# One transpose for four columns of maxima, and the first expert layer of seven sequences inside the attention

### What does this kernel compute?

```python
x = x + linear_attention(layernorm(x))       # layer 0, phi = elu + 1, 16 heads of 8
x = x + experts_choose_tokens(layernorm(x))  # layer 0, 8 experts of 32 hidden units, exact gelu
x = x + causal_attention(layernorm(x))       # layer 1, 16 heads of 64, low-rank keys and values
x = x + experts_and_shared(layernorm(x))     # layer 1, swiglu, 2 groups, top 2 of 8 experts

# experts_choose_tokens
route = masked_top2 / masked_top2.sum(axis=0) * Bx
_, seq_ids = top_k(route.transpose(2, 0, 1), Sx // 2)   # each expert takes half of a sequence's tokens
h = gelu(xg @ W1[e] + b1[e]); o = h @ W2[e] + b2[e]; scatter-add of o

# causal_attention
att = softmax(where(causal, q @ k.T * HEAD_SIZE ** -0.5, -inf)); y = (att @ v) @ w_out
```

### What was edited?

Three things change. The four columns of negated maxima (two heads, two halves of the tokens) stand 32 columns apart in a tile of zeros and are turned by one transpose into rows 0, 32, 64 and 96 of one 97x128 result, which ScalarE copies to row 0 of q_hi in four pieces. The first expert layer runs ahead of the attention for sequence 0 alone; for sequences 1 to 7 its three TensorE parts (spread of the choice, outputs, transposes) stand in steps of the attention and borrow bank 7 between the turned scores and the scores; the two parts of the next layer move to that same place. The first two products of the weights go ahead of the routes' transpose, and two keys-and-values products behind it; the subtraction on the raw weights (fold_out) goes into the chunk loop of the first stage. A dummy exponential stands behind the last gelu, and self32 and b2b have 128 rows of which those past 64 are zero.

```diff
-        self32 = sb("self32", [B * E, S])
+        self32 = sb("self32", [128, S])
-        negm = sb("negm", [128, 2, C, 2])
+        negm = sb("negm", [128, 2, C, 2, 32])
+        def next_slot(i):
+            b, r = i // NP, i % NP
+            if r == NP - 1 and b + 2 < B:
+                return "spread", b + 2
+            if r == 0 and 0 <= b < B - 1:
+                return "outputs", b + 1
+            if r == 4 and 0 <= b < B - 1:
+                return "turn", b + 1
+            if r in (2, 3) and 1 <= b < B:
+                return ("turn3", "logits3")[r - 2], b - 1
+            return None, None
 ...
-            chunks(pool, ((2, key_values), (2, cut_low)))
+            chunks(pool, ((2, key_values), (2, cut_low), (2, fold_out)))
 ...
+                if i % NP == 2 and i // NP < B - 1:
+                    root("s3", i // NP + 2, slice(C, 2 * C))
 ...
+            act.activation(warm[:], ones[0:1, 0:1], ACT.Exp)
 ...
-                act.copy(q_hi[0:1, k % RING], PS[0:1, 1, :].rearrange("p (h t) -> p h t", h=2)).then_inc(s["a_mc"], 1)
+                for c in range(C):
+                    for h in range(2):
+                        row = 32 * (2 * c + h)
+                        last = act.copy(q_hi[0:1, k % RING, h, 128 * c:128 * c + 128], PS[row:row + 1, 1, 0:128])
+                last.then_inc(s["a_mc"], 1)
 ...
-            a_steps(act, (next_layer, high_queries, exps, maxima, keep_values, beginning), last=NK)
+            a_steps(act, (high_queries, exps, slot, maxima, keep_values, beginning), last=NK)
 ...
-            short(v, ((0, choose), (2, apply_s3), (1, residual_s3), (1, moments_s3), (2, low_tokens)))
+            choose(0, 0)
+            residual_s3(0, 2)
+            moments_s3(0)
+            apply_s3(0)
+            low_tokens(0, 3)
 ...
+            def layers(i):
+                b, r = i // NP, i % NP
+                if r == 0 and 1 <= b < B:
+                    moments3(b - 1)
+                if r == 1 and 1 <= b < B:
+                    apply3(b - 1)
+                if r == 2 and b < B - 1:
+                    moments_s3(b + 1)
+                if r == 3 and 0 <= b < B - 1:
+                    apply_s3(b + 1)
 ...
-            a_steps(v, (low_queries, next_layer, row_max, add_heads, end_sequence, beginning), last=NK)
+            a_steps(v, (low_queries, row_max, slot, add_heads, layers, beginning), last=NK)
 ...
             hidden0(0)
             hidden0(1)
-            keys_values(2)
-            keys_values(3)
+            multiplied(0)
+            multiplied(1)
             pe.wait_ge(s["s2_rt"], 1)
 ...
-            for i in range(8):
-                multiplied(i)
-                if i < 6:
-                    hidden0(i + 2)
+            keys_values(2)
+            keys_values(3)
+            for i in range(2, 8):
+                hidden0(i)
+                multiplied(i)
 ...
-                for h in range(2):
-                    for c in range(C):
-                        o = S * h + 128 * c
-                        last = pe.transpose(PS[0:1, 1, o:o + 128], negm[:, k % 2, c, h:h + 1], ident[:])
-                last.then_inc(s["a_mT"], 1)
+                four = negm[:, k % 2].rearrange("p c h n -> p (c h n)")[:, 0:97]
+                pe.transpose(PS[0:97, 1, 0:128], four, ident[:]).then_inc(s["a_mT"], 1)
 ...
-                if i % NP == 2 and i // NP >= 1:
-                    pe.wait_ge(s["a3_hi"], i // NP)
-                    pe.wait_ge(s["a3_lo"], i // NP)
-                if i % NP == 3 and i // NP >= 1:
-                    pe.wait_ge(s["a3_lgs"], i // NP)
+                work, n = next_slot(i)
+                for name in {"spread": ("s3_hm",), "outputs": ("s3_res",), "turn": ("s3_hi", "s3_lo"),
+                             "turn3": ("a3_xs", "a3_hi", "a3_lo"), "logits3": ("a3_lgs",), None: ()}[work]:
+                    pe.wait_ge(s[name], n + 1)
 ...
-            a_steps(pe, (next_layer, project, scores_t, scores, attend, turn_max, values), last=NK)
+            a_steps(pe, (project, scores_t, slot, scores, attend, turn_max, values), last=NK)
```

More of the change, by code:

```diff
@@ L122, in build @@
         selb = sb("selb", [B * E, S], BF16)
-        self32 = sb("self32", [B * E, S])
+        self32 = sb("self32", [128, S])
         hs = early[:, 0:B * 2 * S].rearrange("p (b n t) -> p b n t", b=B, n=2)
         hm = mid[:, 0:4 * S].rearrange("p (r n t) -> p r n t", r=2, n=2)
-        b2b = mid[0:B * E, 4 * S:4 * S + B * D].rearrange("p (b d) -> p b d", b=B)
+        b2b = mid[:, 4 * S:4 * S + B * D].rearrange("p (b d) -> p b d", b=B)
         x2_hi, x2_lo = sb("x2_hi", [128, B, S], F32R), sb("x2_lo", [128, B, S], F32R)
@@ L133, in build @@
         wq_raw, wo_raw = (wraw[:, n, :].rearrange("p (k a) -> p k a", k=NP) for n in (2, 3))
+        warm = sb("warm", [1, 1])
         pT = sb("pT", [128, 2, 3 * S])
-        negm = sb("negm", [128, 2, C, 2])
+        negm = sb("negm", [128, 2, C, 2, 32])
         rden = sb("rden", [128, 2, 2, C, 1])
@@ L298, in _ @@
             pool.memset(xn2[:, :, 0:1], 1.0)
+            pool.memset(negm[:], 0.0)
+            pool.memset(self32[:], 0.0)
             pool.memset(neghalf[:], -0.5).then_inc(s["nh"], 1)
@@ L324, in cut_low, with fold_out @@
                 pool.tensor_tensor(wloc[:, k, :], wstage[:, c, :], whic[:, k, :].bitcast(F32), ALU.subtract).then_inc(s["w_split"], 1)
+            def fold_out(k, c, b):
+                if k != NT // 2:
+                    return
+                pool.wait_ge(s["ld_w2"], 16 * 5)
+                pool.tensor_copy(fold[:, 0:1], wdt[:, 0:1])
+                pool.tensor_copy(fold[:, 1:], wq_raw[:, :, 0]).then_inc(s["m_fold"], 1)
+                pool.wait_ge(s["m_fold"], 1)
+                pool.tensor_tensor(wdt[:], wdt[:], fold[:, 0:1].broadcast_to([128, D]), ALU.subtract)
+                pool.tensor_tensor(wq_raw, wq_raw, fold[:, 1:, None].broadcast_to([128, NP, D]), ALU.subtract).then_inc(s["m_fold"], 1)
             for part in range(2):
                 root("s1", 1 + part, PARTS[part])
-            chunks(pool, ((2, key_values), (2, cut_low)))
+            chunks(pool, ((2, key_values), (2, cut_low), (2, fold_out)))
             for part in range(2):
                 root("s1", 3 + part, PARTS[part])
[L332 to L337, removed]
             def made_low(i):
@@ L350, in _ @@
             pool.wait_ge(s["s3_h"], B)
-            pool.tensor_tensor(b2b, b2a[:, None, :].broadcast_to([B * E, B, D]), rows[:, :, None].broadcast_to([B * E, B, D]),
+            pool.memset(b2b, 0.0).then_inc(s["s3_b2"], 1)
+            pool.wait_ge(s["s3_b2"], 1)
+            pool.tensor_tensor(b2b[0:B * E], b2a[:, None, :].broadcast_to([B * E, B, D]), rows[:, :, None].broadcast_to([B * E, B, D]),
                                ALU.mult).then_inc(s["s3_b2"], 1)
@@ L356, in _ @@
             pool.memset(u129[:, :, :, :, D:D + 1], 1.0).then_inc(s["ones"], 1)
-            def root_s3(b, par, _):
-                root("s3", b + 1)
-            short(pool, ((1, root_s3),))
+            root("s3", 1, slice(C, 2 * C))
             def causal_zeros(i):
@@ L470, in _, with high_tokens @@
             gelu(1)
+            made_high(0)
+            made_high(1)
             keys_values(2)
             keys_values(3)
-            for i in range(8):
+            for i in range(2, 8):
+                gelu(i)
                 made_high(i)
-                if i < 6:
-                    gelu(i + 2)
-            def high_tokens(b, par, _):
+            act.activation(warm[:], ones[0:1, 0:1], ACT.Exp)
+            def high_tokens(b, bank):
                 act.wait_ge(s["s3_xT"], b + 1)
-                act.copy(x2_hi[:, b, :], PS[:, 3, 0:S]).then_inc(s["s3_hi"], 1)
-            short(act, ((2, high_tokens),))
+                act.copy(x2_hi[:, b, :], PS[:, bank, 0:S]).then_inc(s["s3_hi"], 1)
+            high_tokens(0, 3)
             act.wait_ge(s["ones"], 2)
@@ L536, in logits3, with slot @@
                 act.copy(gcb[:, b, :, 0:2], lg[:, :, 0:2]).then_inc(s["a3_lgs"], 1)
[L538 to L543, removed]
+            def slot(i):
+                work, b = next_slot(i)
+                if work == "turn":
+                    high_tokens(b, 7)
+                if work == "turn3":
+                    turned3(b)
+                if work == "logits3":
+                    logits3(b)
             def gate_exp(n, i):
@@ L603, in moments_all, with moments, normalised @@
                     v.tensor_scalar(veps[:, T], mv[:, T, 1], LN_EPS, None, ALU.add).then_inc(s["s1_va"], 1)
-            def moments(b, link, start, stage):
+            def moments(b, link, start, stage, at=0):
                 for c in range(C):
-                    last = v.bn_stats(stats[:, c, :], Xb[:, b, c, :])
+                    last = v.bn_stats(stats[:, at + c, :], Xb[:, b, c, :])
                 link(last, start, apart=True)
                 for c in range(C):
-                    last = v.bn_aggr(mv[:, c, :], stats[:, c, :])
```

(130 more changed lines are left out.)

### What does the profiler show before the change?

The page is one execution under the profiler, slowest core; times in us unless marked ns, Lnnn a source line. Parts: engine busy times, 40 slices in busy tenths (PEclk is TensorE's granted clock), DMA queues, the critical chain, the costliest instruction groups (busy, mean ns, idle before and its releaser), DMA issues.

```text
span 616.9 us, 10157 instructions
## 1 busy us (share of the span) xinstructions
PE 549.7 (89%) x3442; PEld 460.4 (75%) x3442; DVE 409.0 (66%) x1095; ACT 243.8 (40%) x476; POOL 175.2 (28%) x250
## 2 busy tenths in 40 slices
PE   1999976999859999999989989999999897879995
PEld 0555545776648988988979979889889787768984
DVE  4699986764835675665666656756656679577673
ACT  1233323543035555454545545445554542121220
POOL 2665643034201111111111111111211111335655
PEclk9999995758979999999999999999999999899998
DMA  6301000000000000000000000000000000000000
GB/s 172 139 22 26 23 8 0 2 0 1 0 2 1 0 1 2 1 1 1 2 2 1 1 1 1 2 1 2 1 1 2 2 1 0 2 9 18 9 17 17
DMA packets 7052, 7.58 MB, mean 12 GB/s; under 512 B 1888, under 2 KB 5920, under 8 KB 7008
## 3 DMA queue, kind: packets, MB, share of 16 engines
q1 hardware_dynamic: 7008, 7.01, 3.8%
HBM read 5.96 MB, written 1.05 MB: 11 GB/s over the span
## 4 chain that ended last, share of the span: by engine, by line
PE 59%; DVE 15%; issue 12%; POOL 10%; ACT 2%; DMA 1%; POOLq 0%; SPq 0%; DVEq 0%; ACTq 0%
PE PS L1225 12%; PE PS L248 8%; PE PS L249 8%; PE PS L250 8%; PE PS L1193 4%; PE PS L1178 4%; POOL mid L384 3%; POOL rstd L305 2%; PE PS L1043 2%; PE PS L1180 2%; PE PS L1094 2%; DVE X L810 2%; PE PS L1033 2%; PE PS L1073 2%; POOL mid L386 2%
## 5 line engine op out<-in xcount | busy, mean ns | idle before, releaser
L369 POOL TENSOR_SCALAR_AFFINE_SELECT pT<-pT 128x256 f32<-128x256 f32 x128 | 49.5, 411 | 267.3 <-ACT pT L503 267.3
L782 DVE TENSOR_TENSOR q_lo<-PS,q_hi 128x512 fp32r<-128x512 f32 x64 | 44.3, 692 | 82.7 <-ACT q_hi L494 82.7
L1225 PE MATMUL PS<-U,pT 128*128 128x129 f32 x768 | 96.3, 275 | 0.0
L1225 PEld LDWEIGHTS PS<-U,pT 128*128 128x128 f32 x768 | 91.5, 193 | 0.1
L810 DVE SCALAR_TENSOR_TENSOR X<-PS,rden,X 128x128 f32<-128x128 f32 x256 | 78.1, 347 | 4.5
L512 ACT CAST q_hi<-PS 1x512 fp32r<-1x512 f32 x64 | 36.9, 576 | 106.0 <-PE PS L1193 106.0
L503 ACT ACTIVATE pT<-PS 128x768 f32<-128x768 f32 x64 | 51.9, 811 | 28.7 <-PE PS L250 28.6
L793 DVE TENSOR_REDUCE negm<-PS 128x2 f32<-128x512 f32 x64 | 44.2, 690 | 18.9 <-PE PS L1180 18.4
L1178 PE MATMUL PS<-x_hi,q_hi 128*128 128x256 f32 (+1 forms) x256 | 44.8, 286 | 0.0
L248 PE MATMUL PS<-q_lo,x_hi 128*128 128x512 f32 (+1 forms) x128 | 43.2, 338 | 0.7 <-ACT q_hi L512 0.7
L249 PE MATMUL PS<-q_hi,x_lo 128*128 128x512 f32 (+1 forms) x128 | 43.1, 337 | 0.0
(11 more groups left out here) (201 smaller groups left out, 1249.3 us busy)
## 6 DMA issues: line engine op xcount, KB each, us to landing
U<-in_wraw SPq DMA_DIRECT2D x4, 512.0 KB, 5.4
wstage<-in_wcut SPq DMA_DIRECT2D x16, 104.0 KB, 2.0
X<-in_x SPq DMA_DIRECT2D x4, 256.0 KB, 3.9
out<-X SPq DMA_DIRECT2D x8, 128.0 KB, 1.9
expand<-in_c_expand SPq DMA_DIRECT2D x1, 256.0 KB, 3.8
wqkv<-in_wqkv SPq DMA_DIRECT2D x1, 192.0 KB, 3.3
w1a<-in_w SPq DMA_DIRECT2D x1, 128.0 KB, 2.6
w2a<-in_w SPq DMA_DIRECT2D x1, 128.0 KB, 2.3
```

Of the source, the lines that this page charges most:

```text
L369: last = pool.affine_select(out=blk, in_=blk, compare_op=ALU.is_ge, fill=0.0, base=0, pattern=[[0, 2], [1, 128]], channel_multiplier=-1)
L782: v.tensor_tensor(q_lo[:, k % RING], PS[:, 0, :].rearrange("p (h t) -> p h t", h=2), q_hi[:, k % RING].bitcast(F32), ALU.subtract).then_in ...
L1225: last = pe.matmul(Y[:, h, c, :], pT[:, k % 2, o:o + 128], u129[:, p // 2 % RING, kt, 2 * (p % 2) + h, :], start=(kt == 0), stop=(kt == c))
```

### What were the times without the change?

| | before |
|---|---|
| median of 3 runs | 632.15 us (629.99 to 635.08) |
| the profiled execution's own time | 618.59 us |
| its span | 616.9 us |
| busy: PE, DVE, ACT, POOL | 549.7, 409.0, 243.8, 175.2 us |
| chain that ended last | PE 59%, DVE 15%, issue 12%, POOL 10%, ACT 2% |
| L1193, the transposes of the maxima | 38.4 us busy, 256 of them, 272 ns each |
| L512, the copy of the turned maxima | 36.9 us busy, 64 of them, 576 ns each |
| PE busy from 152 to 173 us (first expert layer) | 16.31 of 21 us, granted clock 0.94 |
| PE busy from 181 to 300 us (attention) | 114.42 of 119 us, granted clock 1.00 |
| PE busy from 300 to 480 us (attention) | 172.94 of 180 us, granted clock 1.00 |

### Did it help?

Change in run time: -5.8%.

| | before | after |
|---|---|---|
| median of the timed executions | 632.19 us (4, 629.99 to 635.08) | 585.13 us (4, 583.09 to 586.89) |
| ratio, 95% interval | | 0.9415 [0.9339, 0.9491] |
| the profiled execution's own time, its span | 618.59, 616.9 us | 583.76, 582.1 us |
| busy: PE, DVE, ACT, POOL | 549.7, 409.0, 243.8, 175.2 us | 520.2, 408.8, 267.8, 176.2 us |

The kernel became 47 us faster; 27 were forecast, and 585.1 lies under the range of 596 to 618. One thing has to be said to read the numbers: executions of the kernel before lie between 618 and 635 us by TensorE's granted clock, and the one whose rows stand above (618.6 us) is from the fast end, while its timed ones are from the other.

The account below looks back on a forecast made before the run. TensorE was taken to set the attention's pace, with the first expert layer ahead as a chain through all engines. 632 - 22.5 - 17 - 11.5 - 1 + 13 + 13 = 606 us; predicted 605, range 596 to 618.

Parts of the forecast that it names:

- the price of that stage: First expert layer ahead of the attention: seven sequences leave it at 3.21 us each, 22.5 us removed.
- The transposes: Attention steps: one transpose in place of four columns saves about 0.27 us in each of 64 steps, 17 us.
- The waits at the start of a step: Next layer's transposes and logits leave step starts, where TensorE waited 0.77 us for ScalarE: 14 places, 11 to 12 us removed.
- Moved work: The expert layer's TensorE work comes back inside the busy attention: some 1.9 us a sequence, 13 us added.
- The lent bank: Emptying it behind the row maxima before the values' product: 0.4 to 0.7 us, four times a sequence, 13 us added.
- The thin margin: ScalarE's four maxima copies, 1.04 us in all, end near 305.4, scores want them near 305.6; failing gives back 17 us.
- The early load of the exponential: Loading the exponential early may give 1 us.
- The products of the weights only trade places: 0.: Products of the weights put ahead of the routes only swap with equally long ones: no gain, 0 us.

### Why was the prediction right or wrong?

The direction and the main mechanism were right; the size was wrong, by 20 us (605 us forecast, 585.1 measured).

**The main cause of the gain** is that seven sequences no longer go through a stage of their own in front of the attention. Putting that part alone into the old kernel brought the median to 590.1 us, against 632.7 for the old kernel beside it. In the traces of two executions in which the products ahead of the stage ran at half clock (1.2 GHz), it cut the stage from 42.5 to 9.1 us and the span by 33.6 us (632.5 to 598.9), with the attention behind it about as long as before (344.3 and 343.4 us), although it now does the moved work.

**The step that failed: the price of that stage.** The forecast took 7 x 3.21 = 22.5 us from the trace of an execution of 618.6 us and subtracted it from a median of 632. In that execution the stage ran nearly at full clock (0.94 of 2.4 GHz), and for it the price was right: 30.3 us became 9.1 in the changed kernel, 21.2 us less. In another execution of the old kernel, of 634.2 us like the timed ones, the granted clock from 152 to 173 us was 0.50, TensorE was busy all of the 21 us, and a sequence cost 4.90 us. There the term is 33.5 us, 11 more than said. The profiled execution's own time stood 13.6 us below the median, and the forecast didn't ask which stage those 13.6 us belong to. Of the 15.6 us between two such executions 12.2 were this stage's.

**The attention: four terms, one sum.** The forecast had 17 us off for the transposes, 11.5 off for waits at the start of steps, and 13 and 13 added for moved work and for emptying the lent bank: 2.5 us shorter. It became 8.4 us shorter (343.9 to 335.5, from the first product to the last heads' product of the two traces that stood at hand, the old one of 618.6 us).
- The transposes: a plain step went from 4.89 to 4.58 or 4.59 us; 64 x 0.31 would be 20 us. Right for a plain step, a little small; but see below.
- The waits at the start of a step: 0.93 us at one such place (the last product of the values started at 272.97, the next start was due 0.23 later and came at 274.13), 13 us if all 14 are like it; the trace puts TensorE's idle time at these places at 5.4 and 5.1 us in all. Right.
- Moved work: the starts of the next instructions moved by 1.25 us for the outputs, 0.41 for the spread and 0.14 for the turn, 1.8 us a sequence, 12.6 us. Right.
- The lent bank: 0.58 us behind the spread's choice and about 0.31 behind each of the three smaller ones, 1.5 us a sequence, 10.6 us against 13. A little too much.
These add up to 10 us off. The terms of the transposes and of the lent bank aren't independent, though: with four transposes put back, the kernel was 10.1 us slower, not 20 (attention 345.4 us against 335.5). At a lent bank, four transposes hide VectorE's emptying (the next product comes 0.37 us behind the first of them); behind one, TensorE waits for VectorE and comes after 0.36 us as well. Two traces with the products of the weights at half clock agree: the attention took 343.4 us with only the expert layer moved, and 334.0 with the one transpose as well. The medians agree less well: with only the expert layer moved, so with four transposes too, it was 590.1 us, 5.0 above the changed kernel and 5.1 under the 595.2 with four transposes put back. The three executions near 590 us have no trace, and what sets them apart stays open.

**The thin margin held.** Four copies in place of one were feared to delay the scores. They took 1.07 us (258 ns each, 0.26 was estimated) and in a plain step ended 0.14 us before they were needed, with no wait. The early load of the exponential, 1 us in the forecast, stood in every changed kernel and wasn't measured by itself.

**"The products of the weights only trade places: 0."** Between the trace of the old kernel at 634.2 us and that of the new one, the stretch from the routes' transpose to the first spread went from 26.1 to 19.6 us: the granted clock from 120 to 130 us was 0.51 in the old trace and 1.00 in the new, that is 1.2 and 2.4 GHz. The forecast left the clock out. As a part the new order of these products, with the subtraction ahead, is worth little: alone on the old kernel it made 626.3 us where the executions beside it had a median of 626.0, because the clock was at its lower level in the expert stage behind it (43.7 us); undone in the new kernel it cost 4 us (589.1 against 585.1, with a range of 583 to 590, so barely clear of the spread of executions).

**Sum by stages**, spans of 632.5 and 582.1 us: up to the first spread 5.7 us off (145.01 to 139.27), expert stage 33.5 off, attention 8.8 off, the rest 2.3 off (100.6 to 98.3, not looked into): 50.4 us, where the forecast's terms make 26: 11 us more in the expert stage, 6 more in the attention (8.8 against 2.5), 6 ahead of the first spread and 2 behind the attention where nothing was forecast but 1 us for the exponential. The medians differ by 47.1.

### What carries over to other kernels?

When the profiled execution is faster than the median that a price is to be subtracted from, the missing time sits in some stage; ask which stage would be longer at half clock, and price a removed stage at both levels of TensorE's clock. A stage that is bound by a chain at full clock can be bound by TensorE at half clock, so moving its products into a busy stretch at full clock saves more than the full-clock trace says (33.5 us here, not 21.2). And two savings that end at the same wait (here a shorter transpose and a bank that has to be emptied) don't add.

### What did the runs show of the hardware?

**TensorE's clock can stay at its lower level while the engine is never idle.** In the execution of 634.2 us of the old kernel the granted clock was 0.51 and 0.50 from 120 to 144 us with TensorE busy 24.0 of 24 us, 0.71 to 152 us, and 0.50 with 21.0 of 21 us busy from there to 173 us. Before it, the clock had been 0.50 from 100 to 110 us, behind a stretch with TensorE busy 3.14 of 10 us, and 0.83 from 110 to 120 us with TensorE busy 8.52 of 10 us. In the execution of 618.6 us the same stretches had 0.50 and 0.53 up to 144 us, then 1.00 to 152 us and 0.94 to 173 us. TensorE was busy 14.0 of 14 us from 130 to 144 us in both, and from 144 to 148 us it was busier in the execution whose clock then fell (3.29 of 4 us at 0.93, then 0.50) than in the one whose clock stayed (2.98 of 4 us at 1.00), so these rows don't show what decides. In the Trainium skill, "TensorE: Matmul & The Clock Gate", section "What's actually happening", the clock goes back to its upper level after sustained activity; the trace of 634.2 us doesn't agree, if busy time is what counts.

**VectorE's comparisons from one SBUF tile to another stretched while GpSimd worked.** The two comparisons behind the choice took 0.28 us each in the old kernel, between GpSimd instructions that ended at 133.86 and began at 136.60 us:
```profile
134.25 0.28 DVE L743 TENSOR_SCALAR selb<-rank 64x256 bf16<-64x256 f32 x1
134.46 0.28 DVE L744 TENSOR_SCALAR self<-rank 64x256 f32<-64x256 f32 x1
```
In the new one they took 1.83 and 1.34 us, with three GpSimd instructions on two SBUF tiles each beside them, and stood on the path (TensorE waited 4.74 us for the second). VectorE and GpSimd of the kernel after:
```profile
134.59 1.89 POOL L373 TENSOR_TENSOR mid<-b2a,rows 64x1024 f32<-64x1024 f32 x1
...
136.02 1.83 DVE L773 TENSOR_SCALAR selb<-rank 64x256 bf16<-64x256 f32 x1
136.45 2.52 POOL L364 TENSOR_TENSOR N_lo<-made,N_hi 128x512 fp32r<-128x512 f32 x2
...
137.78 1.34 DVE L774 TENSOR_SCALAR self<-rank 64x256 f32<-64x256 f32 x1
```
The 2.6 us come with the faster products: GpSimd's part now falls on the end of the choice. The Trainium skill, "SBUF — State Buffer", section "Who interferes with whom", says that VectorE's tensor_scalar in a two-port mode and GpSimd block each other for whole instructions; the trace agrees, the first comparison ends (137.85) just behind GpSimd's instruction that ended near 137.7. The other traces fit. With the old order of the products of the weights and the old place of the subtraction on the raw weights, the products ran at half clock, GpSimd was idle at this place, and both comparisons took 0.28 us. With the old order alone put back, the first began at 135.37 us, just ahead of a GpSimd instruction (135.42), and took 0.28 us; the second took 3.19 us and ended at 138.77, behind the end of GpSimd's second instruction after it (near 138.6). No run moved GpSimd's work away at full clock, so what it would give isn't measured.
